# Cross attention without GpSimd arithmetic: differences on VectorE, seeds in PSUM by ScalarE, two places for turned blocks

**Profile.** The page is one execution under the profiler, slowest core; times in us unless marked ns, Lnnn a source line. Parts: engine busy times, 40 slices in busy tenths (PEclk is TensorE's granted clock), DMA queues, the critical chain, the costliest instruction groups (busy, mean ns, idle before and its releaser), DMA issues. The chain is left out here.

```text
span 1479.9 us, 17654 instructions
## 1 busy us (share of the span) xinstructions
PE 1366.7 (92%) x6228; PEld 1105.7 (75%) x6228; DVE 1061.3 (72%) x1408; ACT 596.1 (40%) x1041; POOL 455.2 (31%) x364
## 2 busy tenths in 40 slices
PE   7999697998979989889799898999999999999999
PEld 6788476776868777677577676777777788888887
DVE  6666667787876777868677776767776666777675
ACT  3332333343333343424334333255543335676561
POOL 3006734314334044332441430044433003112123
PEclk9999898999989989999999999999999999999999
DMA  7565254563653735546346344380330345997766
GB/s 252 171 226 172 103 190 138 163 205 116 205 164 120 236 113 165 185 135 201 126 155 209 122 132 145 126 242 1 114 131 17 114 142 188 324 325 260 273 251 213
DMA packets 103031, 254.30 MB, mean 172 GB/s; under 512 B 10096, under 2 KB 56240, under 8 KB 89456
## 3 DMA queue, kind: packets, MB, share of 16 engines
q1 hardware_dynamic: 89280, 194.02, 39.9%
q0 software_dynamic: 10784, 48.93, 9.6%
q10 hardware_dynamic: 2880, 10.22, 1.7%
HBM read 210.67 MB, written 41.42 MB: 170 GB/s over the span
## 5 line engine op out<-in xcount | busy, mean ns | idle before, releaser
L37 PE MATMUL banks<-V_hi,b_PT_hi 128*128 128x512 f32 x512 | 215.0, 420 | 74.1 <-DVE b_PT_lo L1615 73.9
L38 PE MATMUL banks<-V_lo,b_PT_hi 128*128 128x512 f32 x512 | 210.2, 411 | 0.0
L39 PE MATMUL banks<-V_hi,b_PT_lo 128*128 128x512 f32 x512 | 209.8, 410 | 0.0
L37 PEld LDWEIGHTS banks<-V_hi,b_PT_hi 128*128 128x128 f32 x512 | 103.2, 202 | 109.3 <-DVE b_PT_lo L1615 87.7
L2697 DVE TENSOR_TENSOR e_lo<-e_raw,e_hi 128x1024 fp32r<-128x1024 f32 x80 | 96.4, 1242 | 34.0 <-ACT e_hi L2524 33.1
L39 PEld LDWEIGHTS banks<-V_hi,b_PT_lo 128*128 128x128 f32 x512 | 102.4, 200 | 23.3
L38 PEld LDWEIGHTS banks<-V_lo,b_PT_hi 128*128 128x128 f32 x512 | 103.1, 201 | 21.3
L1674 DVE SCALAR_TENSOR_TENSOR resid<-resid,b_alpha,banks 128x1024 f32<-128x1024 f32 x60 | 76.3, 1272 | 55.7 <-PE banks L39 55.7
L1615 DVE TENSOR_TENSOR b_PT_lo<-b_p_in,b_PT_hi 128x512 fp32r<-128x512 f32 x64 | 57.4, 897 | 64.0 <-ACT b_PT_hi L1373 64.0
L37 PE MATMUL banks<-b_k_hi,QT_hi 128*128 128x512 f32 x256 | 100.3, 392 | 3.0 <-DVE b_k_lo L1599 3.0
L1373 ACT ACTIVATE b_PT_hi<-b_p_in 128x512 fp32r<-128x512 f32 x64 | 40.1, 627 | 156.2 <-DMA b_p_in<-pt_dram 155.9
(11 more groups left out here) (359 smaller groups left out, 3431.9 us busy)
## 6 DMA issues: line engine op xcount, KB each, us to landing
b_v_raw<-kv SPq DMA_DIRECT2D x30, 1024.0 KB, 5.6
e_raw<-w_up SPq DMA_DIRECT2D x40, 512.0 KB, 5.0
e_raw<-w_down SPq DMA_DIRECT2D x40, 512.0 KB, 6.3
b_k_raw<-kv SPq DMA_DIRECT2D x19, 1024.0 KB, 5.2
raw<-kv SPq DMA_DIRECT2D x18, 1024.0 KB, 5.2
b_s<-mask POOLq DMA_DIRECT2D x32, 512.0 KB, 5.0
pt_dram<-b_turned SPq DMA_DIRECT2D x64, 256.0 KB, 2.2
b_p_in<-pt_dram SPq DMA_DIRECT2D x256, 64.0 KB, 3.6
```

What stands on the lines that cost most here:

```text
L37: pe.matmul(out, lhs_hi, rhs_hi, start=first, stop=False, skip_group_check=onto)
L38: pe.matmul(out, lhs_hi, rhs_lo, start=False, stop=False, skip_group_check=onto)
L39: return pe.matmul(out, lhs_lo, rhs_hi, start=False, stop=last, skip_group_check=onto)
```

**Old kernel.**

| what | before |
|---|---|
| time, median of 3 (us) | 1485.35 (1483.82 to 1485.54) |
| profiled execution: time, span (us) | 1481.66, 1479.9 |
| PE busy | 1366.7 us, 92% |
| DVE busy | 1061.3 us, 72% |
| ACT busy | 596.1 us, 40% |
| POOL busy | 455.2 us, 31% |
| mean granted TensorE clock | 0.969 |
| idle of PE before the first matmuls of `values` (L37), released by DVE b_PT_lo | 73.9 us |
| DVE `accumulate` (L1674), 128x1024, x60 | 76.3 us, mean 1272 ns |
| DVE `values_lo` (L1604), 128x2048, x30 | 98.8 us, mean 3295 ns |
| DVE `keys_lo` (L1599), 128x1024, x62 of them | 89.9 us, mean 1463 ns |
| ACT `keys_hi` (L1347), 128x1024, x62 of them | 64.8 us, mean 1053 ns |
| ACT `copy_first` (L1379), 128x512 out of PSUM, x8 in 300 to 700 us | 4.8 us, mean 600 ns |
| POOL `offer` (L884), 128x512, x48 | 86.3 us, mean 1818 ns |
| POOL `combine` (L877), 128x1024, x26 of them | 65.3 us, mean 2528 ns |

**Reference program.**

```python
Q = jnp.einsum('bqe,fe->bqf', x, Wq) + bq
K_new = jnp.einsum('bqe,fe->bqf', x, Wk) + bk
V_new = jnp.einsum('bqe,fe->bqf', x, Wv) + bv
...
scores = jnp.einsum('bqe,bke->bqk', Q, K) * scale + attention_mask
attn = jax.nn.softmax(scores, axis=-1)
return jnp.einsum('bqk,bke->bqe', attn, V)
```

**Patch.** GpSimd keeps only its mask loads in this stage. The differences of key blocks (`combine`) go to VectorE. The rows' `accumulate` goes from VectorE and is split in two on ScalarE: `seed_rows` writes alpha times the old rows into the PSUM banks of a step before its matmuls, which then accumulate onto them, and `take_rows` copies the sum back to `resid`. The first product is copied into the bank of product 2, which accumulates onto it, instead of into SBUF, and `offer` is gone. `turned` and `p_in` have two places each, with semaphores of their own. In VectorE's list `scored(n + 5)` now comes before `keys_lo(j + 12)`.

```diff
@@ SP
+                if n >= 2:
+                    sp.wait_ge(b["pt_lo"], n - 1)
-                if n >= 1:
-                    sp.wait_ge(b["pt_lo"], n)
...
-                    sp.dma_start(p_in[rows, :].rearrange("p (i r) -> p i r", i=4),
+                    sp.dma_start(p_in[rows, n % 2, :].rearrange("p (i r) -> p i r", i=4),
@@ POOL
-                    pool.tensor_tensor(out[:, es, :], in0[:, es, :], in1[:, es, :], ALU.subtract).then_inc(combined, 1)
...
-                    pool.tensor_tensor(masks[group][:, t, :], masks[group][:, t, :], first[:, t, :],
-                                       ALU.add).then_inc(b["offered"], 1)
...
             for s_ in range(PAIRS_OF_CHUNKS):
                 n = PER_PAIR * s_
-                combine(2, s_)
-                offer(1, s_)
                 pool.wait_ge(b["turned"], n + 2)
                 load_masks(0, n + 4)
-                offer(0, s_)
-                combine(3, s_)
-                offer(2, s_)
...
@@ PE
-                            if i in (0, 2) and s_:
-                                pe.wait_ge(b["added"], added_at(s_ - 1, (2 if i == 0 else 6) + t))
+                            if i == 0 and s_:
+                                pe.wait_ge(b["added"], added_at(s_ - 1, 2 + t))
...
-                                              first=i in (0, 2, 5) and h == 0 and e == 0, last=h == 1 and e == 1, onto=i not in (0, 2, 5))(pe)
+                                              first=i in (0, 5) and h == 0 and e == 0, last=h == 1 and e == 1, onto=i not in (0, 5))(pe)
...
-                if n >= 2:
+                if 2 <= n < TB:
                     pe.wait_ge(b["acc_done"], n - 1)
+                if n >= TB:
+                    pe.wait_ge(b["seeded"], n - TB + 1)
...
-                                              first=k == 0, last=k == 3)(pe)
+                                              first=n < TB and k == 0, last=k == 3, onto=n >= TB)(pe)
@@ ACT
             def copy_first(s_, t):
                 product_done(act, s_, 0, t)
                 if s_:
-                    act.wait_ge(b["offered"], 6 * s_)
-                act.activation(first[:, t, :], score_bank(s_, 0, t), ACT.Copy).then_inc(b["copied"], 1)
+                    act.wait_ge(b["added"], added_at(s_ - 1, 6 + t))
+                act.activation(score_bank(s_, 2, t), score_bank(s_, 0, t), ACT.Copy).then_inc(b["copied"], 1)
+
+            def take_rows(n):
+
+                act.wait_ge(b["pv"], 2 * n + 2)
+                act.activation(resid[:, TILE_OF[n % PER_PAIR], :], O_ps(n), ACT.Copy).then_inc(b["acc_done"], 1)
+
+            def seed_rows(n):
+
+                c = n % PER_PAIR
+                act.wait_ge(b["acc_done"], n - 1)
+                act.activation(O_ps(n), resid[:, TILE_OF[c], :], ACT.Copy, scale=alpha[:, c:c + 1]).then_inc(b["seeded"], 1)
...
                 if s_:
                     values_hi(vh - 1)
                     pt_hi(n - 4)
+                    take_rows(n - 5)
+                    seed_rows(n - 3)
...
                 values_hi(vh + 2)
                 pt_hi(n + 2)
+                take_rows(n + 1)
+                if s_:
+                    seed_rows(n + 3)
                 exps(n + 6)
                 pt_hi(n + 3)
                 exps(n + 7)
...
@@ DVE
-                dve.transpose(turned[:, :], masks[block_of(c)[0]][:, c % 2, :]).then_inc(b["turned"], 1)
+                dve.transpose(turned[:, n % 2, :], masks[block_of(c)[0]][:, c % 2, :]).then_inc(b["turned"], 1)
...
-                    op = dve.scalar_tensor_tensor(resid[:, tile, :], resid[:, tile, :], alpha[:, c:c + 1], O_ps(n),
-                                                  ALU.mult, ALU.add)
-                op.then_inc(b["acc_done"], 1)
...
+                    dve.tensor_tensor(out[:, es, :], in0[:, es, :], in1[:, es, :], ALU.subtract).then_inc(b["prepared"], 1)
...
                 keys_lo(j + 2)
                 keys_lo(j + 3)
+                combine(2, s_)
...
                 hold(s_, 1, 0)
                 hold(s_, 1, 1)
+                combine(4, s_)
                 keys_lo(j + 8)
...
-                accumulate(n)
                 pt_lo(n + 1)
                 scored(n + 4)
+                scored(n + 5)
                 keys_lo(j + 12)
-                scored(n + 5)
                 turn(n + 4)
                 keys_lo(j + 13)
                 turn(n + 5)
                 values_lo(vh + 2)
-                accumulate(n + 1)
                 pt_lo(n + 2)
...
                 if s_ < PAIRS_OF_CHUNKS - 1:
+                    keys_lo(j + 14)
                     keys_lo(j + 15)
-                turn(n + 7)
-                accumulate(n + 2)
+                    combine(5, s_ + 1)
+                    combine(3, s_ + 1)
```

More of the change, by code:

```diff
@@ L504, in attention @@
     PT_hi, PT_lo = PT
-    names = """products copied offered added stats exp_done turned pt_stored pt_loaded pt_hi pt_lo pv acc_done sum_done
-        v_hi v_split q_hi q_split recip""".split()
+    names = """products copied added stats exp_done turned pt_stored0 pt_stored1 pt_hi pt_lo pv seeded acc_done sum_done
+        qv_hi v_split prepared recip""".split()
     b = {n: m.sem("b_" + n) for n in names}
@@ L511, in attention @@
     v_loaded = in_loaded[1]
+    pt_loaded = (in_loaded[0], m.sem("b_pt_loaded"))
     raws = X["kraw"]
@@ L515, in attention @@
     k_hi, k_lo = X["k_hi"], X["k_lo"]
-    masks, first = X["masks"], X["first"]
+    masks = X["masks"]
     out_weights = [m.sem(f"c_out_weights{i}") for i in range(2)]
@@ L543, in attention @@
         bank = F["bank"]
-        p_in, turned = at("b_p_in", [P, W], F32, "lr"), at("b_turned", [P, W], F32, "lr", 2048)
+        p_in, turned = X["p_in"], at("b_turned", [P, 2, W], F32, "lr")
         v_raw = at("b_v_raw", [P, 2, D], F32, "V_hi1", 8192)
@@ L591, in key_half, with prepared_queries, prepared_keys @@
             return j // 14, j % 14 // 2, j % 2
+        def prepared_queries(i):
+            return 7 + i
+        def prepared_keys(s_, op, h):
+            at_op = {5: 0, 3: 2, 2: 4, 4: 6}[op] + h + 1
+            return 8 * s_ + at_op + (4 if s_ or op == 4 else 0)
         def block_of(c):
@@ L733, in store_turned @@
                 sp.wait_ge(b["turned"], n + 1)
-                sp.dma_start(pt_dram[n % PT_RING], turned[:, :]).then_inc(b["pt_stored"], 16)
+                sp.dma_start(pt_dram[n % PT_RING], turned[:, n % 2, :]).then_inc(b[f"pt_stored{n % 2}"], 16)
             def load_turned(n):
-                sp.wait_ge(b["pt_stored"], 16 * (n + 1))
-                if n >= 1:
-                    sp.wait_ge(b["pt_lo"], n)
+                sp.wait_ge(b[f"pt_stored{n % 2}"], 16 * (n // 2 + 1))
+                if n >= 2:
+                    sp.wait_ge(b["pt_lo"], n - 1)
                 for j in range(4):
                     rows = slice(32 * j, 32 * j + 32)
-                    sp.dma_start(p_in[rows, :].rearrange("p (i r) -> p i r", i=4),
+                    sp.dma_start(p_in[rows, n % 2, :].rearrange("p (i r) -> p i r", i=4),
                                  pt_dram[n % PT_RING].rearrange("(i k) (j r) -> j k i r", i=4, j=4)[j]
-                                 ).then_inc(b["pt_loaded"], 16)
+                                 ).then_inc(pt_loaded[n % 2], 16)
             def pair_of_chunks(s_):
@@ L761, in pair_of_chunks @@
                 if not last:
-                    sp.wait_ge(combined, 8 + 8 * (s_ + 1))
+                    sp.wait_ge(b["prepared"], prepared_keys(s_, 4, 1))
                     load_key("x2", s_ + 1)
@@ L879, in offer @@
[L879 to L883, removed]
-                    pool.tensor_tensor(masks[group][:, t, :], masks[group][:, t, :], first[:, t, :],
-                                       ALU.add).then_inc(b["offered"], 1)
-            combine(0, 0)
-            combine(1, 0)
             for s_ in range(PAIRS_OF_CHUNKS):
@@ L1402, in pair_of_chunks @@
                 if s_:
-                    values_hi(vh)
                     pt_hi(n - 3)
                 keys_hi(j + 4)
+                if s_:
+                    values_hi(vh)
+                    take_rows(n - 4)
+                    seed_rows(n - 2)
                 keys_hi(j + 5)
@@ L1413, in pair_of_chunks @@
                     pt_hi(n - 2)
+                    take_rows(n - 3)
+                    seed_rows(n - 1)
                 keys_hi(j + 6)
@@ L1417, in pair_of_chunks @@
                     pt_hi(n - 1)
+                    take_rows(n - 2)
+                    seed_rows(n)
                 keys_hi(j + 8)
@@ L1422, in pair_of_chunks @@
                     values_hi(vh + 1)
+                    take_rows(n - 1)
+                    seed_rows(n + 1)
                 keys_hi(j + 10)
@@ L1427, in pair_of_chunks @@
                 pt_hi(n + 1)
+                take_rows(n)
+                if s_:
+                    seed_rows(n + 2)
                 keys_hi(j + 12)
@@ L1439, in pair_of_chunks @@
                     keys_hi(j + 15)
+                take_rows(n + 2)
```

(80 more changed lines are left out.)

36 lines of the change are left out of this document (17 added, 19 removed).

**Estimate beforehand.** TensorE was taken to bound cross attention: 5 us idle and 4 us clock saved, about 1 back, so 8 us per pair, 64 over 8 pairs, less about 3 at the start, giving 1424 us, range 1385 to 1462.

**Effect.** The edit saved 5.5% of the run time.

The changed kernel takes 1404.03 us in the median (1401.36 to 1405.72, 4 runs), against 1485.42 us before: a ratio of 0.9453 (95% interval 0.9434 to 0.9471), 81 us less. It was forecast at 1424 us, between 1385 and 1462.

A forecast was written before the change was run, and what follows sets the result against it.

The forecast's parts named there:

- TensorE bounds the stage: Cross attention: 360 matmuls of a pair at 0.227 us each need 81.6 us, against 96.3 us per pair in the stretch shown.
- the clock: TensorE's matmuls at a lower granted clock behind waits: about 6 us per pair, of which 4 were to go.
- The wait of 5.09 us: TensorE before values, while V's low part took 6.45 us beside GpSimd's work instead of 2.29; should vanish without GpSimd's arithmetic.
- Two places bring about 1.5 us per pair: Load of the turned block, behind a value load in the queue: two places bring it forward only by about 1.5 us.
- The late block: Turned block landing late: ScalarE waited 4.72 us for it, TensorE 3.00 us; 1 to 2 us of the wait were kept.
- VectorE's trade: VectorE's list: 8 accumulates of 1.27 us exchanged for 8 differences of at most 1.46 us; shorter only by the slowed instructions.
- ScalarE has room: ScalarE gets 16 instructions of 1.05 us, 17 us per pair on top of 34, and stays under two thirds busy.
- new small waits: Differences between holds and low parts of keys, under a microsecond to spare before product 4: about 1 us comes back.
- The start loses about 3 us: Start, outside the 8 pairs: the change was to lose about 3 us there.

**Why the prediction was right in direction and range, and what it left out.**

Most of the 81 us come from TensorE waiting less for VectorE's low parts of turned blocks: 24.2 us instead of 73.9, with the mean granted clock at 0.989 instead of 0.969. Of the parts that the runs took away from the changed kernel one at a time, the second place for the block that VectorE turns is the largest. With that place alone taken away the kernel took 1439.1 us instead of 1404.0, 35 us more; with the key differences alone back on GpSimd 24 us more, 10 of them at the start; with the accumulates alone back on VectorE 11 us more. All these kernels have the changed order of the engines' lists, in which, besides what the section on the change tells, the last two turns of a pair stand side by side and one low part of the values comes after two blocks of scores. On the old division of work, in these changed lists, the kernel took 1485.0 us with one place and 1428.8 with two, a difference of 56 us; the differences on VectorE then brought it to 1415.1 and the accumulates on ScalarE to 1404.0.

With one place, a turn has to wait until the store of the last block has landed, 2.0 to 2.2 us after its issue in the median, and VectorE, which takes its list in order, stands still. In the changed lists that came to 64 to 67 us in 32 waits, and all the low parts behind each stall came later.

This is what the changed lists need, and it is not what stands ahead of the waits in the kernel before. There the stalls were 35.3 us in 26 waits, and only 9 of TensorE's 29 waits for such a low part have one in VectorE's run of work ahead of them, counted back to where VectorE last waited for the result of TensorE or ScalarE; had each us of those stalls come off the wait behind it, that would be 8.0 of the 73.9 us (what a stall did by making a block's own store and load later is not counted in that). Its seven longest waits, 3.8 to 6.6 us and 38.4 in all, stand right behind a low part of V (V_lo) that took 6.4 to 6.5 us beside GpSimd's key differences. Five of the seven have no stall ahead of them at all, such as this one, in the kernel before:

```profile
715.40 0.70 DVE L1657 STREAM_TRANSPOSE b_turned<-b_s 128x512 f32<-128x512 f32 x1
716.03 1.95 DVE L1662 SCALAR_TENSOR_TENSOR b_total<-b_total,b_alpha,b_rowsum 128x1 f32<-128x1 f32 x1
...
719.04 0.70 DVE L1657 STREAM_TRANSPOSE b_turned<-b_s 128x512 f32<-128x512 f32 x1
719.67 1.96 DVE L1662 SCALAR_TENSOR_TENSOR b_total<-b_total,b_alpha,b_rowsum 128x1 f32<-128x1 f32 x1
...
722.28 4.70 POOL L877 TENSOR_TENSOR raw<-raw 128x1024 f32<-128x1024 f32 x2
722.74 6.40 DVE L1604 TENSOR_TENSOR V_lo<-b_v_raw,V_hi 128x2048 fp32r<-128x2048 f32 x1
...
730.26 0.68 DVE L1615 TENSOR_TENSOR b_PT_lo<-b_p_in,b_PT_hi 128x512 fp32r<-128x512 f32 x1
...
730.99 0.80 PE L37 MATMUL banks<-V_hi,b_PT_hi 128*128 128x512 f32 x1 [6.54 <-DVE b_PT_lo L1615]
```

From 714.26 to 730.26 us VectorE worked without a pause. At the durations that these instructions have without GpSimd beside them (2.29 us for V_lo, 0.18 for each small sum) it would have been 7.7 us less, an estimate, and more than TensorE's wait. So two causes can each make this wait, and the change exchanges them: it takes GpSimd's slowdown out, and its new order and VectorE's own differences would have put stalls and work in its place, had the turned block not got a second place.

Point by point:

- **TensorE bounds the stage, at 81.6 us per pair.** Right. The pair went from 95.4 to 85.5 us and no further than that pace allows; idle time gave 6.2 us of it and the clock 3.7, where 5 and 4 were forecast.
- **The wait of 5.09 us comes from GpSimd slowing the low part of V, and should vanish with GpSimd's arithmetic.** The reading fits the kernel before, by the rows above, and in the steady pairs of the changed kernel the wait is gone. But GpSimd's arithmetic gone is not enough for it. In the changed lists with one place for the load and the store, and with the accumulates on VectorE, V_lo took 2.29 us throughout, the same wait was still 2.8 to 3.9 us in seven pairs, TensorE waited 67.8 us for these low parts in all, and the kernel took 1467.2 us, a gain of 18.
- **Two places bring about 1.5 us per pair.** This is the step that failed. The prediction priced the place where the block is loaded, and put the one that it is stored from at nothing without a reason. With one place for the load as well the kernel took 1438.4 us and with two 1439.1, so the load place gave nothing; the store place gave 35 us in the changed kernel and 56 on the old engines, 4 to 7 us per pair. The rows of the kernel before could have raised the question: VectorE sat idle for 35.3 us ahead of its turns, released by the store.
- **The late block keeps 1 to 2 us of its wait.** The wait stayed, but it did not shrink: 1.6 to 3.2 us, 2.3 in the mean of the eight pairs, against 2.4 before.
- **VectorE's trade is about even, and ScalarE has room.** Right. The differences take 1.22 us each. With the accumulates back on VectorE the kernel took 1415.1 us, so the room they leave was worth 11 us, 16 in the pairs less what the tail took back; the takes and seeds on ScalarE are 1.01 and 1.12 us each.
- **About 1 us per pair comes back as new small waits.** Not seen: TensorE's waits for low parts of the keys all lie before 200 us, in both kernels, 16.8 us before and 11.3 now.
- **The start loses about 3 us.** Wrong: it gained 9.3. At the start GpSimd's differences, 2.3 to 3.4 us each and in a row, stood ahead of the first products, and TensorE waited 11.9 us at 175 us. VectorE forms them in 1.22 us. With the differences back on GpSimd that wait was 12.0 us again, and 45 fewer matmuls began between 100 and 200 us. The tail took most of it back, 7.5 us, which the prediction did not have: with the accumulates on VectorE again it was gone (567.3 us from the last low part of V to the end, 575.0 in the changed kernel, 568.0 before). The changed lists normalize the first rows only after the last low parts, and TensorE waits 2.9 us for them at 852.9 us, where there was no such wait; how much of the 7.5 us this explains was not tested.

The sum came out 20 us short of the measured gain, within the range: 8 us per pair were forecast and 9.9 measured (15 us over 8 pairs), and 12 us were lost on the sign of the start, less the 7.5 us of the tail. That it was so close is partly luck. All that it priced, with the single place for the store kept, gave 46 us (1439.1 against 1485.4) where 61 were forecast, and the store place, which it did not price, gave the other 35.

What stays open: what each part gives in the lists of the kernel before. The kernel with the old division of work and one store place differs from the kernel before in three things, the first product seeded instead of added by GpSimd, two load places, and the order of the lists. Together they came to nothing (0.9999), but not because they did nothing: in the new order a turn waits for the store longer, 65.6 us in 32 waits against 35.3 in 26, and the long V_lo of a pair took 4.5 us instead of 6.4. So the order may have cost what it and the seeds gave, and part of the 56 us may be the price of that order with a single place. No run adds the second place alone to the kernel before, and none brings GpSimd's additions to the masks back. What GpSimd's slowdown cost the kernel before is read from its trace, and not shown by a run.

**What to carry to other kernels.**

Take all long waits of the busiest engine, and for each add up what filled the in-order list's run of work ahead of the awaited result: slowed instructions, stalls that another queue ends, and plain work. Then do it again for the order that the change makes, since a change of order can put a stall where a slowed instruction was. A buffer that is only written out can deserve a second place as much as one that is read in: here the place of the store was worth 35 us and that of the load nothing. The parts of such a change are not additive: taken from the finished kernel one at a time, the store place, the differences and the accumulates cost 35, 24 and 11 us, while GpSimd's arithmetic gone without the second places and without the move of the accumulates gained 18. So take each part away from the finished kernel, add each to the old one, and treat a new order of the lists as a part of its own; here the last two were not done.

**What the runs showed of the hardware.**

GpSimd slows some of VectorE's instructions and not others. Beside its work, instructions with all their inputs in SBUF grew: V_lo from 2.29 to 6.55 us, and even a sum of 128x1 from 0.18 to 1.96 us. Instructions that read one operand from PSUM did not: in the 400 us from 300 to 700 of the kernel before, additions of scores took 687 ns in the mean, 692 in the changed kernel, and the accumulates 1273, where they took 1278 with GpSimd's arithmetic gone. The Trainium skill, "SBUF — State Buffer", section "SBUF: two separate sides", says that VectorE and GpSimd share one pair of ports under an exclusive lock, which a VectorE instruction with two SBUF inputs needs against a GpSimd instruction that reads SBUF. The rows of this case agree: in the rows of the kernel before shown above, V_lo started at 722.74 us beside two differences of GpSimd that ended at 726.98, and ended at 729.14, 2.16 us after them, where it takes 2.29 us alone. GpSimd pays as well: with the differences back on it in the changed lists, those of one group took 3.20 us each between 300 and 700 us, against 2.50 before and 1.22 on VectorE.

Small GpSimd adds of 128x128 in a row, each waiting for the last, took 680 ns each, more than a quarter of the 2.5 us of a 128x1024 difference for an eighth of its columns, and they slowed a long instruction of VectorE less (V_lo 2.39 us in the mean) though they kept GpSimd busy twice as long.
